# One of sixteen row tiles picked by matmuls in the first edge pass, and node phases with a statistics instruction, scores by matmul and wide products

**Profiler page.** How to read it: one execution, slowest core, us unless ns; L and a number is a source line. 1 busy time by engine, 2 the same in 40 slices (tenths; PEclk the granted TensorE clock), 3 DMA queues, 4 the chain that set the end, 5 groups by cost and what they waited for, 6 DMA issues and landing times.

```text
span 2254.0 us, 50380 instructions
## 1 busy us (share of the span) xinstructions
PE 1732.3 (77%) x13240; PEld 1433.6 (64%) x13241; DVE 1541.1 (68%) x3941; ACT 959.3 (43%) x2267; POOL 1433.1 (64%) x1453
## 2 busy tenths in 40 slices
PE   3666666666766667666799999999999995298597
PEld 2555455554555455545688888888888884276486
DVE  8555555555555555555688888888888887655457
ACT  6555555555555555553122222222222223353262
POOL 6777777777777777774677777777777761300011
PEclk9888888888788888886799999999999995599798
DMA  5222222222222222221233333333333320000000
GB/s 187 78 77 76 77 77 79 75 79 77 75 79 76 77 77 75 79 77 40 44 66 62 68 68 62 67 68 63 67 68 64 67 55 12 18 6 11 12 6 23
DMA packets 203706, 141.54 MB, mean 63 GB/s; under 512 B 128981, under 2 KB 180345, under 8 KB 203547
## 3 DMA queue, kind: packets, MB, share of 16 engines
q0 software_dynamic: 56448, 101.24, 18.8%
q1 hardware_dynamic: 146683, 38.33, 7.6%
q10 hardware_dynamic: 544, 1.61, 0.2%
HBM read 132.81 MB, written 8.25 MB: 63 GB/s over the span
## 4 chain that ended last, share of the span: by engine, by line
POOL 35%; issue 28%; PE 16%; DVE 11%; DMA 4%; ACT 4%; DVEq 1%; POOLq 1%; ACTq 0%; PEldq 0%; PEld 0%
POOL turns L458 17%; POOL early L458 17%; PE banks L968 7%; DMA early<-table_x,idx 4%; PE banks L825 4%; ACT turns L581 2%; PE banks L831 2%; PE banks L817 1%; PE banks L916 1%; PE banks L1028 1%; DVE shared L1236 1%; DVE shared L1225 1%; DVE shared L1224 1%; DVE small L1223 1%; DVE small L1226 1%
## 5 line engine op out<-in xcount | busy, mean ns | idle before, releaser
L458 POOL DMA_INDIRECT early<-table_x,idx x784 | 764.8, 976 | 248.4 <-issue 231.0
L458 POOL DMA_INDIRECT turns<-table_msg,idx x588 | 574.9, 978 | 183.7 <-issue 180.9
L825 PE MATMUL banks<-turns,early 128*128 128x200 bf16 x2352 | 290.9, 285 | 263.1 <-DMA early<-table_x,idx 263.0
L825 PEld LDWEIGHTS banks<-turns,early 128*128 128x128 bf16 x2352 | 229.2, 111 | 322.6 <-DMA early<-table_x,idx 314.2
L916 PE MATMUL banks<-acc,late 125*128 125x240 bf16 x3528 | 388.5, 267 | 31.4 <-DVE turns L1441 31.4
L916 PEld LDWEIGHTS banks<-acc,late 125*128 125x128 bf16 x3528 | 339.8, 99 | 53.7 <-issue 36.8
L1328 DVE TENSOR_TENSOR counts<-counts,banks 125x625 f32 x196 | 157.8, 805 | 292.6 <-PE banks L825 292.4
L817 PE MATMUL banks<-late 128*125 128x500 bf16 x784 | 310.0, 473 | 49.0 <-DVE late L1311 22.9
L1308 DVE TENSOR_SCALAR late<-iota,turns 128x626 bf16<-128x626 f16 x784 | 261.0, 396 | 113.5 <-issue 61.0
L581 ACT ACTIVATE turns<-iota,turns 128x200 bf16<-128x200 f16 x784 | 294.7, 449 | 0.1
L1434 DVE TENSOR_SCALAR late<-srow,nodes 125x512 bf16<-125x512 f16 x882 | 271.9, 376 | 33.1 <-issue 28.8
(11 more groups left out here) (178 smaller groups left out, 2369.3 us busy)
## 6 DMA issues: line engine op xcount, KB each, us to landing
early<-table_x,idx POOLq DMA_INDIRECT x784
turns<-in_ea_t SPq DMA_DIRECT2D x196, 64.0 KB
turns<-in_src SPq DMA_DIRECT2D x49, 224.0 KB
turns<-table_msg,idx POOLq DMA_INDIRECT x588
table_x<-late SPq DMA_DIRECT2D x5, 420.0 KB
x<-in_x_windows SPq DMA_DIRECT2D x5, 320.0 KB, 7.3
acc<-in_x_t SPq DMA_DIRECT2D x1, 1562.5 KB, 8.3
table_att<-shared SPq DMA_DIRECT2D x5, 288.8 KB
```

The source lines that it names most:

```text
L458: pool.indirect_dma_start(rows[:, b, k, 0:TABW[l]] if l > 0 else xrows[:, b, k, :, :].rearrange("p m f -> p (m f)"), None, tables[l].ap(), ...
L825: last = pe.matmul(to, xrows[:, b, k, m, :], kinds[:, k, :], start=(k == 0 and m == 0), stop=(k == T - 1 and m == 2))
```

**Starting point.**

| what | value |
|---|---|
| median of 3 runs | 2252.86 us (2252.76 to 2254.61) |
| the profiled execution's own time | 2255.86 us |
| its span | 2254.0 us |
| TensorE matmul, weight load busy | 77%, 64% |
| VectorE busy | 68% |
| GpSimd busy | 64% |
| ScalarE busy | 43% |
| first edge pass | up to about 1040 us |
| second edge pass | about 1095 to 1859 us |
| node phase 2 | about 1859 to 1968 us |
| node phase 3 with the counts of layer 2 | about 1968 to 2135 us |
| counts of layer 3 and the last chunk | about 2135 to 2254 us |

**Computes.**

```python
# 0: relations        msg = einsum('nd,rdo->rno', x, weight)[edge_type, src]
out0 = relu(segment_sum(msg, dst) + x @ self_loop_weight + bias)
# 1: messages         h = leaky_relu(concat(x[src], edge_attr_32) @ W1.T, 0.01)
out1 = leaky_relu(concat(x, segment_sum(h, dst) / max(deg, 1)) @ W2.T + b2, 0.01)
# 2: attention        h = (x @ W.T).reshape(N, 4, 32); hl = leaky_relu(h, 0.2)
e = exp(sum(hl * att[:, :32], -1)[src] + sum(hl * att[:, 32:], -1)[dst])
out2 = segment_sum(h[src] * (e / (segment_sum(e, dst)[dst] + 1e-9))[..., None], dst) + bias
# 3: sums             proj = relu(concat(x, segment_sum(x[src], dst)) @ W + b)
out3 = proj / max(norm(proj), 1e-12)
# each of the four:   x = layernorm(x + out)
```

**Modification.** In the first edge pass the last tile of the third group of each turn is no longer gathered. Its source numbers are loaded to all partitions (SyncE), shifted for five windows at a time (ScalarE), compared with the node numbers into 25 one-hots (VectorE, five instructions a turn), and TensorE picks the rows by 25 matmuls of 384 columns; ScalarE copies them where the gather would have put them. The table of pieces for this stays on chip, 16 of its 25 windows in another buffer, loaded back from memory ahead of the first pick. In the node phases mean and variance come from bn_stats and bn_aggr, one instruction of each for a window; x is stored by ScalarE instead of VectorE; the attention scores are matmuls of the bent projections, computed transposed once more, with the attention vectors as columns; W1 and W2 of layer 1 are one product; the counts of edges come with the product with W2; the splits into bf16 pieces read the high halves of the float32 words and take fewer steps, some of them on ScalarE; and in node phases 3 and 4 the additions of window sums stand behind the steps of a chunk instead of between them.

```diff
+PB0 = 2
+BLOCK = 5
+NB = NW // BLOCK
+PQ0 = (0, 1, 2, 3, NB)
+MOVED = 16
+ADDS_AFTER = {3: ((0, 1, 2), (3, 4)), 4: ((0, 1, 2, 3, 4), ())}
...
+            def load_sources0(start):
+                for lo, hi in SPLIT:
+                    sp.dma_start(src0[lo:hi, :], src[bass.ds(start, GE)].partition_broadcast(hi - lo)
+                                 ).then_inc(s_src_in, 16)
+
+            sp.wait_ge(s_ranges, 2)
+            load_sources0(PB0 * GE)
+            sp.wait_ge(s_prod_read[0], len(CUTS) - 1)
+            sp.wait_ge(s_xpout, TURN * NC)
+            for lo, hi in SPLIT:
+                sp.dma_start(xmoved[lo:hi, :, :], tables[0].ap()[0:MOVED * WIN, :]
+                             .rearrange("(w p) f -> p w f", p=WIN)[lo:hi, :, :]).then_inc(s_xpout, 16)
+            with sp.Fori(0, NI - 1) as i:
+                sp.wait_ge(s_srow, i + 1)
+                load_sources0(i * (SLOTS * GE) + (SLOTS + PB0) * GE)
...
-                step(1, pool.tensor_copy(part[0], rows_in))
-                step(2, pool.tensor_tensor(yleft[:, :, :], rows_in, part[0], ALU.subtract))
-                step(3, pool.tensor_copy(part[1], yleft[:, :, :]))
-                step(4, pool.tensor_tensor(yleft[:, :, :], yleft[:, :, :], part[1], ALU.subtract))
-                step(5, pool.tensor_copy(part[2], yleft[:, :, :]))
+                step(1, pool.tensor_tensor(yleft[:, :, :], rows_in, upper_in, ALU.subtract))
+                step(2, pool.tensor_copy(part[0], upper_in))
+                step(3, pool.tensor_copy(part[1], upper_left))
+                step(4, pool.tensor_tensor(part[2], yleft[:, :, :], upper_left, ALU.subtract))
...
+                def source_row0(s):
+
+                    act.wait_ge(s_src_in, s * TURN + TURN)
+                    for o in range(BLOCK):
+                        last = act.activation(srow0[:, o, :], src0.rearrange("p (e k) -> p k e", k=T)[:, T - 1, :],
+                                              ACT.Identity, bias=middle[:, o:o + 1])
+                    last.then_inc(s_srow, 1)
+
+                def copy_picked(i):
+
+                    act.wait_ge(s_picked, i * 4 + 4)
+                    to_sbuf(xrows[:, PB0, T - 1, :, :].rearrange("p m f -> p (m f)"), picked0).then_inc(s_pread, 1)
...
-                to_sbuf(own[:, :, :], flat(p3)[0:WIN, 0:CH * F].rearrange("p (j f) -> p j f", j=CH)
-                        ).then_inc(s_prod_read[2], 1)
+                to_sbuf(own[:, :, :], fives).then_inc(s_prod_read[2], 1)
             def exponentials(c):
                 act.wait_ge(s_scores, c + 1)
-                act.activation(small[:, 6, :], small[:, 4, :], ACT.Exp).then_inc(s_exp, 1)
-                act.activation(small[:, 7, :], small[:, 5, :], ACT.Exp, scale=-1.0).then_inc(s_exp, 1)
+                for a, sign in ((0, 1.0), (1, -1.0)):
+                    act.activation(small[:, 6 + a, :].rearrange("p (j h) -> p j h", j=CH), scores[:, :, a, :], ACT.Exp,
+                                   scale=sign).then_inc(s_exp, 1)
+
+            def keep_rows(c):
                 hold(act, "act", s_tab[2], c + 1)
-                for to in (parts[2][:, bass.ds(c * CH, CH), 0:TABW[2]], acc[:, bass.ds(c * CH, CH), 0:TABW[2]]):
-                    to_sbuf(to, tabs[:, :, :]).then_inc(s_first, 1)
-
-            def node_chunk(n, c, between=(), more=False):
+                to_sbuf(parts[2][:, bass.ds(c * CH, CH), 0:TABW[2]], high(tabs, TABW[2])).then_inc(s_first, 1)
+                to_sbuf(acc[:, bass.ds(c * CH, CH), 0:TABW[2]], tabs[:, :, :]).then_inc(s_first, 1)
...
+                act.activation(small[:, 5, 0:CH], mean_var[:, :, 1], ACT.Sqrt, bias=eps[:, 0:1]).then_inc(s_root[n], 1)
+                if last is not None:
+                    exponentials(last)
...
+                    if n == 2:
+                        act.wait_ge(s_ownt, c + 1)
+                        act.activation(lownT[:, :, :], projected, ACT.Identity, scale=0.2).then_inc(s_fifth, 1)
+                    to_sbuf(x[:, bass.ds(c * CH, CH), :], xn[:, :, :]).then_inc(s_kept, 1)
...
+                if n == 3:
+                    wd = TABW[n]
+                    part = [parts[n][:, bass.ds(c * CH, CH), m * wd:(m + 1) * wd] for m in range(2)]
+                    act.wait_ge(s_tab[n], c + 1)
+                    to_sbuf(part[0], high(tabs, wd)).then_inc(s_first, 1)
+                    act.wait_ge(s_rest, c + 1)
+                    to_sbuf(part[1], high(rest, wd)).then_inc(s_first, 1)
...
+                def pick_rows(s, q):
+
+                    if q == 0:
+                        pe.wait_ge(s_pread, s + 1)
+                    pe.wait_ge(s_shot, s * NB + PQ0[q + 1])
+                    for w in range(PQ0[q] * BLOCK, PQ0[q + 1] * BLOCK):
+                        last = pe.matmul(picked0, srchot0[:, w // BLOCK, w % BLOCK * P:(w % BLOCK + 1) * P],
+                                         pieces_of(w), start=(w == 0), stop=(w == NW - 1))
+                    last.then_inc(s_picked, 1)
+
+                def pick_ahead(i, b, more):
+
+                    if b < PB0:
+                        pick_rows(i, b + 4 - PB0)
+                    elif more:
+                        pick_rows(i + 1, b - PB0)
...
+                    if picks:
+                        pick_ahead(i, b, more)
+
+                    pe.wait_ge(s_rows[0][b], i * (16 * by_pool(0, b)) + 16 * by_pool(0, b))
+                    if b == PB0:
+                        pe.wait_ge(s_pread, i + 2)
...
+                pe.wait_ge(s_xpout, TURN * NC + TURN)
+                for q in range(PB0 + 1):
+                    pick_rows(0, q)
...
+                if n == 2:
+                    for j in range(CH):
+                        last = pe.matmul(win(p0, j)[:, 0:WIN], wg[:, :], xT[:, j, 0:WIN], start=True, stop=True)
+                    last.then_inc(s_ownt, 1)
...
+                for j in range(CH):
+                    if n == 2:
+                        last = pe.matmul(win(five, j)[0:WIN, :], xT[:, j, 0:WIN], wg[:, :], start=True, stop=True)
+                    else:
+                        last = pe.matmul(wide[:, j, 0:(HID + F if n == 1 else 2 * F)], xT[:, j, 0:WIN],
+                                         w12[:, :] if n == 1 else w3[:, :, :].rearrange("p a f -> p (a f)"),
+                                         start=True, stop=True)
+                last.then_inc(s_prod[n], 1)
+                if n == 2:
+                    pe.wait_ge(s_low, c + 1)
+                    pe.wait_ge(s_exp, c * 2 + 2)
+                    for j in range(CH):
+                        last = pe.matmul(scores[:, j, :, :].rearrange("p a h -> p (a h)"), lownT[:, j, :], att_cols[:, :],
+                                         start=True, stop=True)
+                    last.then_inc(s_scores, 1)
...
-                    step(dve.tensor_scalar(col(0), p1[0:WIN, 1, 0:CH], 1.0, None, ALU.max))
+                    step(dve.tensor_scalar(col(0), wide[:, :, F], 1.0, None, ALU.max))
                     step(dve.reciprocal(col(1), col(0)))
-                    step(dve.tensor_tensor(tb[:, :, :], wide(p2), each(1), ALU.mult))
+                    for j in range(CH):
+                        step(dve.scalar_tensor_tensor(tb[:, j, :], wide[:, j, 0:F], col(1)[:, j:j + 1], bc[:, j, :],
+                                                      ALU.mult, ALU.add), j == CH - 1)
                     dve.sem_inc(s_mread[n])
-                    step(dve.tensor_tensor(tb[:, :, :], tb[:, :, :], bc, ALU.add))
                     step(dve.scalar_tensor_tensor(ta[:, :, :], tb[:, :, :], 0.01, tb[:, :, :], ALU.mult, ALU.max))
...
-                    step(dve.tensor_tensor(ta[:, :, :], ta[:, :, :], each(1), ALU.mult))
-                    step(dve.tensor_tensor(ta[:, :, :], ta[:, :, :], xc, ALU.add))
-                if n > 0:
-
-                    step(dve.tensor_reduce(col(2), ta[:, :, :], X, ALU.add))
-                    step(dve.scalar_tensor_tensor(ta[:, :, :], each(2), -1.0 / F, ta[:, :, :], ALU.mult, ALU.add))
-                    step(dve.tensor_tensor(tb[:, :, :], ta[:, :, :], ta[:, :, :], ALU.mult))
-                    step(dve.tensor_reduce(col(0), tb[:, :, :], X, ALU.add))
-                    dve.sem_inc(s_var[n])
-                    dve.wait_ge(s_root[n], c * roots + roots)
-                    step(dve.reciprocal(col(2), col(5)))
-                if n == 4:
-                    dve.tensor_tensor(xc, ta[:, :, :], each(2), ALU.mult).then_inc(s_xn[4], 1)
-                    step(dve.tensor_copy(col(6), col(2)))
-                else:
-
-                    dve.wait_ge(s_xtp[n], c + 1)
-                    step(dve.tensor_tensor(xn[:, :, :], ta[:, :, :], each(2), ALU.mult))
-                    dve.sem_inc(s_xn[n])
-                    step(dve.tensor_copy(xc, xn[:, :, :]))
+                    for j in range(CH):
+                        step(dve.scalar_tensor_tensor(ta[:, j, :], ta[:, j, :], col(1)[:, j:j + 1], xc[:, j, :],
```

(109 more changed lines are left out.)

200 lines of the change are left out of this document (104 added, 96 removed).

**Outcome.** The kernel now needs 3.7% less time.

The changed kernel takes 2170.03 us (median of 4 runs, 2167.75 to 2172.88) against 2253.74 us before (4 runs): a ratio of 0.9629, 95% interval 0.9612 to 0.9646. It is 83.7 us faster. The prediction said 2145 us with a range of 2112 to 2180 us.

A forecast was written before the change was run, and what follows sets the result against it. GpSimd's gathers, one every 1.25 us, were taken to bound the first edge pass, and VectorE's full-width steps the node phases. Gains of 55 + 28 + 10 + 12 + 3 = 108 us gave 2145 us, range 2112 to 2180 us.

The forecast's parts named there:

- The engines with room: First edge pass: 25 matmuls add 4.1 us a turn to TensorE, giving 17.9 of 18.75; VectorE and ScalarE get about 2 each.
- The strongest rival: First edge pass: TensorE at half clock needs over 21.5 us a turn, pass 75 us longer, kernel 2275 us; slower given 0.05.
- The pass: First edge pass: 49 gathers fewer at 1.25 us each make 61 us, of which 55 us were taken as gain.
- the 6 us held back: First edge pass: the forecast took 55 us of the 61 us computed for the dropped gathers.
- Node phase 1: Node phase 1, taken like all node phases as a chain of full-width VectorE steps of 0.84 us: 10 us faster.
- Node phase 2: Node phase 2: some 7 us off each 18.6 us chunk if ScalarE doesn't take over; 28 us taken for the phase.
- Phase 3: Node phase 3: a chunk takes up to 31.6 us, most of it TensorE's; 12 us gain taken.
- the tail: End of node phase 4, after 103 us of matmuls that stay: 3 us gain.

**Why the prediction was right, and 25 us too low.**

**Main cause.** The first edge pass is set by the number of gathers that GpSimd issues, one every 1.25 us, and the change drops one of sixteen in each of 49 turns; TensorE picks those rows instead, by 25 matmuls a turn. It accounts for about 49 of the 83.7 us. With the sixteenth gather put back beside the picks, and TensorE's granted clock still at 0.98, the kernel took 2229.03 us (one run), 59.0 us more than the change's 2170.03; with the old first pass and the new node phases it took 2217.8 us. The rebuilt node phases are the rest, 35.7 us with them alone.

**The engines with room.** The prediction let TensorE take 17.9 of the 18.75 us of a turn, and said its gaps would shrink and its clock rise. That held, with more room than given: in the middle of the pass it was busy for 659 of 800 us, 15.5 us a turn against 13.8 before, at a granted clock of 1.00 (2.4 GHz) instead of 0.84, a mix with the lower level of 1.2 GHz. The strongest rival, that it would need over 21.5 us a turn at half clock, didn't come about. The higher clock by itself won nothing: GpSimd issued 627 instructions in 800 us at 0.85 and 626 at 1.00.

**The pass: 55 us given, 49 measured.** The prediction had 49 gathers x 1.25 = 61 us and took 55 of them. Steadily the pass does gain 61 us. The term was mis-sized by the start of the pass; the 6 us held back had no cause named, and so it is partly luck that the term is only 6 us off: GpSimd pauses there for 17.3 us instead of 4.4. 61.25 - 12.9 = 48.4 us, and 48.9 were measured. The table that the picks read (1.5 MB) is loaded back just when the picks of turn 0 want it; TensorE waits 7.6 us for it, and beside that ScalarE waits 5.5 us for the next turn's source numbers, whose load is behind the table's, and keeps GpSimd's indices in its queue. With turn 0 gathered whole, without picks, a pause of 12.0 us stayed (2172.2 us), and with the source numbers loaded ahead of the table alone nothing was gained either (2175.0 us); both together cut the pauses to 9.4 us.

**Node phase 1: 10 us faster said, 3.0 us slower measured.** This is the step that failed. The prediction counted VectorE's passes and took phase 1 for a chain of them. VectorE's work did shrink by what was said, from 37.6 to 27.7 us (windows over the phase; columns: us, then busy of PE, PEld, DVE, ACT, POOL, then PEclk, DMA share, GB/s; before, then after):

```profile
1040.00:1097.00 57.00, 32.81 (x164) 29.14 (x162) 37.60 (x57) 13.50 (x31) 23.59 (x26) 0.62 0.11 24
```

```profile
991.00:1051.00 60.00, 33.86 (x112) 27.32 (x111) 27.69 (x99) 16.25 (x36) 16.55 (x21) 0.56 0.10 21
```

But the product for the message table and that for the own part had become one of 208 columns, 3.8 us long, and ScalarE, which works in order, waits for all of it before it makes the root of the variance that VectorE wants to go on. VectorE's wait for roots grew from 2.5 to 13.7 us. With the product alone made two again the phase took 59.3 us, against 67.6 with the change and 64.6 before: the rest of the rebuilding gained 5.3 us here, and the wide product lost 8.3.

**Node phase 2: 28 us said, 22.0 measured.** The prediction took some 7 us of VectorE's steps out of each chunk, "if ScalarE's roots, exponentials and copies don't take over". VectorE's work fell as said, but ScalarE did take over. The phase before, then after (columns as above):

```profile
1854.00:1965.00 111.00, 44.30 (x205) 39.58 (x204) 81.36 (x118) 35.91 (x54) 26.16 (x21) 0.52 0.06 16
```

```profile
1805.00:1894.00 89.00, 53.19 (x262) 47.59 (x260) 47.43 (x158) 41.62 (x63) 17.43 (x16) 0.58 0.08 20
```

VectorE is busy for 34 us less, 6.8 a chunk, and the phase is 22 us shorter: 12 us went into waits, 9 of them for ScalarE's roots, from 2.5 us to 11.4:

```profile
DVE small L1334 <- ACT small L791: 11.4, 5, 4.4
```

The chain of waits through one chunk of 13.2 us (18.6 before) leaves VectorE 1.12 and 0.20 us; the rest is TensorE's transposes and products, and ScalarE's copies, roots and changes of its function table (start us, us, what):

```profile
1835.09 1.12 DVE shared L1336 x4
1836.31 1.32 PE banks L875 x5
1837.65 0.70 ACT shared L586
1838.39 2.51 PE banks L1115 x10
...
1841.52 0.73 ACT x L586
1842.25 0.64 ACT late L586
...
1844.14 1.28 ACT L758
1845.44 0.73 ACT shared L758
1846.18 1.28 ACT L791
1847.48 0.31 ACT small L791
1847.81 0.20 DVE small L1334
```

The 1.28 us without a tile are the table changes, three in a chunk:

```profile
1857.36 1.28 ACT L758 ACT_TABLE_LOAD   x1
...
1859.39 1.28 ACT L791 ACT_TABLE_LOAD   x1
...
1861.01 1.28 ACT L771 ACT_TABLE_LOAD   x1
```

The kernel before had three as well, but they had lain beside VectorE's long chain. The Trainium skill gives about 1283 ns for the load and about 1380 ns of drain with it ("ScalarE: Activation LUTs", What ACT_TABLE_LOAD costs). The trace agrees on the load and not on the drain: ScalarE's copy ends at 1846.17 us and its root starts at 1847.48, 1.31 us later, with the load between. No run takes a table change or a copy off ScalarE here, so what each of them costs the phase is not shown.

Inside the 34 us two errors of the forecast cancel in part, which is luck. Whatever is made for one window at a time costs something for each piece, and the forecast gave that no price. VectorE in one chunk (start us, us, engine, line):

```profile
1865.39 1.39 DVE L1298 SCALAR_TENSOR_TENSOR shared<-banks,small,early 125x128 f32<-125x128 f32 x5 [0.16 <-DVE small L1296]
...
1868.74 1.07 DVE L1326 BATCH_NORM_STATS2 stats<-shared 125x6 f32<-125x128 f32 x5
...
1869.95 0.45 DVE L1329 BATCH_NORM_AGGREGATE mean_var<-stats 125x2 f32<-125x6 f32 x5
```

Five statistics and five aggregations take 1.5 us in place of 3.4 for four full-width steps of 0.84; five scaled additions take 1.4 us in place of two steps, and five normalisations 1.4 us in place of one. On the other side, full-width steps that ran beside GpSimd's splitting into pieces had taken 1.24 to 1.86 us instead of 0.83, in all about 8 us in the phase. With the change most of that splitting falls where VectorE waits, and its full-width steps take 0.83. Without those 8 us VectorE's work would have fallen by 26 us, 5.2 a chunk.

**Phase 3 and the tail: 12 and 3 us said, 11.6 and 0.6 measured.** In phase 3 the shorter VectorE part and the additions moved behind it gave what was said, together; they were not told apart. In the tail the last VectorE chunk got shorter by about 1.4 us, from 11.0 to 9.5 us with the last window sum, while the 625 matmuls before it took 104.4 instead of 103.4 us.

Over all the terms summed to 108 us and 83 were measured between the two traces: 6 short in the pass, 13 in phase 1, 6 in phase 2, 2.4 in the tail and 0.4 in phase 3, and 2.9 us came in the second edge pass, where none had been claimed and whose cause was not looked for.

**What to carry to other kernels.**

Where one engine issues at a fixed pace and waits for nothing, the gain is the number of issues dropped times that pace, and it can be forecast to a few per cent; the start of such a loop has to be costed by itself, by asking which load the first turns need and what is queued behind it. Merging two products is only a saving when nobody waits for the first of them: here an engine that works in order did, and the merged product cost 8 us in a phase that the rest of the change had made 5 us shorter. When steps are taken from the engine that sets a chain, lay the chain of the next engine beside it: in both phases VectorE's work fell by about what was forecast, and 9 to 11 us of it came back as longer waits for ScalarE's roots. When one full-width step is cut into one for each window, give each piece its price: here 0.28 us for a scaled addition or a normalisation, 0.21 for a statistics instruction and 0.09 for an aggregation.

**What the runs showed of the hardware that was not expected.**

The added matmuls made the old ones faster. The key counts of the first pass have a mean of 473 ns before and 387 ns after (same shape, same count), as the granted clock of the pass rose from 0.84 to 1.00 with TensorE busy for 82% of it instead of 69%. With the picks taken out again the clock was 0.85 and the mean 466 ns. So 25 picks a turn, 4.1 us at 0.165 us each, added 1.7 us to TensorE's busy time of a turn (13.8 to 15.5 us). It didn't show in the time, as TensorE doesn't set it.

A gather of 128 rows takes 0.95 us and is issued every 1.25 us whether its rows are 768 bytes (first pass, mean 976 ns) or 320 bytes (second pass, mean 972 ns), and whether VectorE and ScalarE are busy for 56% or for 68 to 72% of the time beside it.

VectorE and GpSimd slowed each other when both worked on float32 tiles. In node phase 2 of the kernel before, the 125x640 addition of the mean message took 1.69 us at 1912.55 us, beside GpSimd's subtractions and casts, and 0.83 us at 1877.26, with GpSimd idle. All twelve full-width steps of the phase that took over 1.0 us overlapped with such work of GpSimd, whose cast took 1.03 us beside them and 0.73 alone. The gathers of the edge passes show nothing of the kind: their pace is the one above.
